# Count matrices of a graph layer, built four nodes at a time with two counts in one PSUM number

**Trace summary.** One profiled execution on the slowest core, in us unless ns is written; L12 is line 12 of the kernel. 1 busy time (PEld: TensorE's weight loads), 2 busy tenths in 40 slices (PEclk: granted clock), 3 DMA queues, 4 the chain that ended last, 5 costly groups with the idle time before them and its releaser, 6 DMA issues.

```text
span 3126.2 us, 67379 instructions
## 1 busy us (share of the span) xinstructions
PE 2693.2 (86%) x25879; PEld 2412.3 (77%) x25880; DVE 1807.8 (58%) x5571; ACT 1349.6 (43%) x2188; POOL 2083.4 (67%) x1905
## 2 busy tenths in 40 slices
PE   2178888888988888889579999999997999999996
PEld 1157767777777777777479999999997999999996
DVE  7678778888898788888545444454541221222222
ACT  2056666766776666767454443444430000000001
POOL 4578878888888778850147776677631777777772
PEclk7589989999999999999589999999998999999998
DMA  4345555554555555543575555555557666666665
GB/s 74 87 117 144 133 127 134 157 140 136 156 143 133 135 136 157 137 126 123 97 229 190 191 187 196 191 173 184 189 187 190 212 203 196 206 201 196 201 197 136
DMA packets 396701, 503.76 MB, mean 161 GB/s; under 512 B 340669, under 2 KB 340733, under 8 KB 371677
## 3 DMA queue, kind: packets, MB, share of 16 engines
q1 hardware_dynamic: 323345, 402.81, 40.5%
q0 software_dynamic: 60416, 93.34, 13.6%
q10 hardware_dynamic: 12616, 3.20, 0.7%
HBM read 362.07 MB, written 137.13 MB: 160 GB/s over the span
## 4 chain that ended last, share of the span: by engine, by line
PE 44%; POOL 20%; DVE 19%; issue 11%; DMA 2%; DVEq 1%; ACT 1%; SPq 1%; POOLq 0%; ACTq 0%
PE psum L1061 25%; POOL arena L1225 17%; PE psum L1043 7%; DVE arena L915 6%; DVE arena L943 4%; PE psum L1076 4%; PE psum L1083 4%; DVE arena L914 3%; DMA arena<-in_edge_attr_dram 1%; DVE arena L927 1%; DVEq L974 1%; PE psum L1096 1%; POOL acc L624 1%; DVE arena L950 1%; PE psum L1028 1%
## 5 line engine op out<-in xcount | busy, mean ns | idle before, releaser
L1225 POOL DMA_INDIRECT arena<-table,srcT x1840 | 1988.3, 1081 | 727.5 <-issue 644.9
L1061 PE MATMUL psum<-arena 125*125 125x193 bf16 (+1 forms) x19200 | 1996.7, 249 | 41.6 <-DMA arena<-counts 23.2
L1061 PEld LDWEIGHTS psum<-arena 125*125 125x125 fp8e4 x19200 | 1859.3, 139 | 181.3 <-DMA arena<-counts 23.6
L1163 ACT ACTIVATE arena<-psum 125x500 fp8e4<-125x500 f32 x1775 | 1153.8, 711 | 766.2 <-PE psum L1043 754.1
L1043 PE MATMUL psum<-arena 128*125 128x500 f16 x1775 | 692.6, 392 | 52.8 <-DVE arena L915 46.0
L915 DVE TENSOR_SCALAR arena<-iota,keyT 128x500 f16<-128x500 f16 x1775 | 616.8, 347 | 0.0
L914 DVE TENSOR_SCALAR arena<-iota,modT 128x125 f16<-128x125 f16 x1775 | 465.4, 262 | 187.4 <-PE psum L1043 178.7
L1043 PEld LDWEIGHTS psum<-arena 128*125 128x125 f16 x1775 | 247.4, 139 | 121.8 <-DVE arena L915 99.1
L927 DVE SCALAR_TENSOR_TENSOR arena<-relT,psum 128x960 bf16<-128x960 f16 x272 | 311.2, 1144 | 49.8 <-PE psum L1148 49.7
L1207 ACT ACTIVATE cneg<-cst 125x1 f32<-125x1 f32 x25 | 5.1, 203 | 702.6 <-DVE arena L1000 702.6
L943 DVE TENSOR_TENSOR arena<-arena 128x650 f32<-128x650 f32 (+1 forms) x334 | 273.7, 820 | 4.2 <-DMA arena<-in_edge_attr_dram 4.1
(11 more groups left out here) (200 smaller groups left out, 964.9 us busy)
## 6 DMA issues: line engine op xcount, KB each, us to landing
arena<-counts SPq DMA_DIRECT2D x121, 1600.0 KB
counts<-arena SPq DMA_DIRECT2D x71, 1600.0 KB
arena<-in_edge_attr_dram SPq DMA_DIRECT2D x166, 320.0 KB
arena<-table,srcT POOLq DMA_INDIRECT x1840
table<-arena SPq DMA_DIRECT2D x8, 1050.0 KB
table<-arena SPq DMA_DIRECT2D x25, 168.0 KB
arena<-table SPq DMA_DIRECT2D x4, 1050.0 KB
arena<-in_x_dram ACTq DMA_DIRECT2D x4, 700.0 KB
```

Of the source, the lines that this page charges most:

```text
L1061: last = pe.matmul(ps_v[n % 2][0:PN, 0:xc], A(slot)[0:PN, j, 0:PN], Xs[0:PN, j, 0:xc], start=(j == 0), stop=(j == J - 1))
L1163: act.activation(A(slot)[0:PN, :, i * SUB:(i + 1) * SUB], ps_b[b % NBANK][0:PN, :].rearrange("p (j r) -> p j r", r=SUB), ACT.Copy, scale=S ...
L1225: pool.indirect_dma_start(out=gbuf(slot)[0:parts, t, :], out_offset=None, in_=tables[k], in_offset=bass.IndirectOffsetOnAxis(ap=idx, axis= ...
```

**Old kernel.**

| What | us |
|---|---|
| median of three runs | 3126.92 (3119.5 to 3129.91) |
| the profiled execution's own time | 3127.74, span 3126.2 |
| PE busy | 2693.2 (86%) |
| PEld busy | 2412.3 (77%) |
| DVE busy | 1807.8 (58%) |
| ACT busy | 1349.6 (43%) |
| POOL busy | 2083.4 (67%) |

**Task.**

```python
# 12500 nodes of 64 features, 200000 edges used, dst ascending
def L0(h, edge, src, dst):                     # x = x + L0(relu(layernorm(x)))
    msg = h[src] + edge
    agg = segment_sum(msg, dst, n)
    y = relu(agg @ W1 + b1) @ W2 + b2
    return batch_norm(y)                       # over the nodes
def conv(x, W, b):                             # degrees with self loops
    return segment_sum((x @ W)[src] * enorm[:, None], dst, n) + b
def L1(h):                                     # x = x + L1(relu(layernorm(x)))
    h = relu(conv(h, W1, b1)); h = GW*h + (1-GW)*h
    return graph_norm(relu(conv(h, W2, b2)))
```

**Patch.** A step takes four nodes instead of five, and a tile 32 steps instead of 25 (the last has one node). One one-hot is multiplied by 1 or 256, by the parity of the node, so that a PSUM number holds the counts of two nodes, and two steps write one bank, interleaved. ScalarE copies a bank once per two steps, as 16-bit integers; the two bytes are then read as fp8 numbers of unit 1/512, and the scale of the result follows. There are six one-hot buffers instead of four. The keys need a third list (the factors), and 18 instead of 14 columns of 128 runs in the setup.

```diff
-SUB = 5
-NSUB = PN // SUB
+SUB = 4
+NSUB = 32
+NAP = 25
...
-NOH = 4
+NOH = 6
...
-SCALE = 16.0
+SCALE = 2.0 ** -9
+ODD = 256.0
...
-                act.append((t + 0.2, "evict", (b, q, i)))
+                if i % 2:
+                    act.append((t + 0.2, "evict", (b, q, i)))
...
-    KC = J * SUB
+    KC = J * SUB // 2
...
             V(dve.scalar_tensor_tensor(out=okay, in0=rel_r, scalar=SUB - 1.0, in1=okay, op0=ALU.is_le, op1=ALU.mult))
+            V(dve.tensor_reduce(mm[:, 3:4], by_run(okay)[:, :, P - 1:P].rearrange("p c e -> p (c e)"), X, ALU.max))
+            V(dve.tensor_tensor(mm[:, 2:3], mm[:, 2:3], mm[:, 3:4], ALU.add))
+            V(dve.tensor_tensor(rel_r, rel_r, okay, ALU.mult))
+            V(dve.tensor_scalar(upper, rel_r, 2.0, None, ALU.is_ge))
+            V(dve.scalar_tensor_tensor(out=odd, in0=upper, scalar=-2.0, in1=rel_r, op0=ALU.mult, op1=ALU.add))
...
-            for mat in (rel_r, src_r1):
+            for mat in (key_r, src_r1, rel_r):
...
-            for tgt in (keyT, modT):
+            for tgt in (keyT, modT, oddT):
...
+                    if tgt is oddT:
+                        dve.tensor_scalar(to, got, ODD - 1.0, 1.0, ALU.mult, ALU.add).then_inc(v_turn, 1)
...
-                    dve.tensor_scalar(ob(v % NOH), iota0[:, 0:PN], modT[:, v:v + 1], None, ALU.is_equal)
+                    dve.tensor_scalar(ob(v % NOH), iota0[:, 0:PN], modT[:, v:v + 1], oddT[:, v:v + 1], ALU.is_equal,
+                                      ALU.mult)
                     dve.tensor_scalar(oh(v % NOH), iota1[:, :], keyT[:, v:v + 1], None,
                                       ALU.is_equal).then_inc(v_oh, 1)
...
-                    if v >= NBANK:
-                        pe.wait_ge(a_ev, v - NBANK + 1)
+                    pair, s = v // 2, v % 2
+                    if s == 0 and pair >= NBANK:
+                        pe.wait_ge(a_ev, pair - NBANK + 1)
...
-                    pe.matmul(ps_b[v % NBANK][0:PN, :], ob(v % NOH), oh(v % NOH), start=True,
+                    to = ps_b[pair % NBANK][0:PN, :].rearrange("p (j s m) -> p j s m", s=2, m=2)[:, :, s, :]
+                    pe.matmul(to, ob(v % NOH), oh(v % NOH).rearrange("p (j m) -> p j m", m=2), start=True,
                               stop=True).then_inc(p_bld, 1)
...
-                    act.activation(A(slot)[0:PN, :, i * SUB:(i + 1) * SUB],
-                                   ps_b[b % NBANK][0:PN, :].rearrange("p (j r) -> p j r", r=SUB), ACT.Copy,
-                                   scale=SCALE, saturate=False).then_inc(a_ev, 1)
+                    act.copy(A2(slot)[0:PN, :, i // 2 * SUB:(i // 2 + 1) * SUB],
+                             ps_b[b // 2 % NBANK][0:PN, :].rearrange("p (j x) -> p j x", x=SUB)).then_inc(a_ev, 1)
```

More of the change, by code:

```diff
@@ L12 @@
 FP8 = mybir.dt.float8e4
+U16 = mybir.dt.uint16
 X = mybir.AxisListType.X
@@ L37 @@
 LAG = 125
-SCALE = 16.0
+SCALE = 2.0 ** -9
+ODD = 256.0
+SEED = 1024
 EPS = 1e-05
@@ L49, in make_plan @@
 def make_plan(k, D, built, groups, with_gather, at0, J, reach):
-    LEAD = NSUB + 6 if k == 0 else 2
-    total = LEAD + D * NSUB + 6
-    start = [LEAD + q * NSUB for q in range(D)]
+    LEAD = NAP + 6 if k == 0 else 2
+    total = LEAD + D * NAP + 6
+    start = [LEAD + q * NAP for q in range(D)]
     pe, act, dve, sp, pool = [], [], [], [], []
@@ L73, in make_plan @@
                 if k == 0:
-                    t = q * NSUB + i + 0.1
+                    t = q * NAP + i * NAP / NSUB + 0.1
                 else:
-                    t = start[q] - 3 * NSUB + 2 + i * (3 * NSUB - 11) / NSUB
+                    t = start[q] - 3 * NAP + 2 + i * (3 * NAP - 11) / NSUB
                 pe.append((t, "bld", b))
-                act.append((t + 0.2, "evict", (b, q, i)))
+                if i % 2:
+                    act.append((t + 0.2, "evict", (b, q, i)))
                 dve.append((t - 3.3, "oh", b))
@@ L83, in make_plan @@
         else:
-            sp.append((start[q] - 3 * NSUB + 0.7, "fetch", q))
-        for i in range(NSUB):
+            sp.append((start[q] - 3 * NAP + 0.7, "fetch", q))
+        for i in range(NAP):
             pe.append((start[q] + i + 0.3, "app", (q, i)))
-        end = start[q] + NSUB - 0.5
+        end = start[q] + NAP - 0.5
         dve.append((end + 1.5, "fold_v", q))
@@ L101, in make_plan @@
     for q in range(D):
-        use.append((start[q] + NSUB + 3.7, "win", q))
+        use.append((start[q] + NAP + 3.7, "win", q))
     use.sort()
@@ L130, in make_plan @@
             act.append((t + 6.4, "hvar", i))
-        t = start[D - 1] + NSUB + 1.3
+        t = start[D - 1] + NAP + 1.3
         dve.append((t, "count", 0))
@@ L157, in make_plan @@
         for q in range(3):
-            sp.append((start[D - 4 + q] + NSUB + 1.0, "fetch2", q))
+            sp.append((start[D - 4 + q] + NAP + 1.0, "fetch2", q))
         t = 0.5
@@ L166, in make_plan @@
         sp = [(t, kind, v) for t, kind, v in sp if kind != "fetch" or v >= 3]
-        sp.append((start[D - 3] + NSUB + 1.0, "xlast", 0))
+        sp.append((start[D - 3] + NAP + 1.0, "xlast", 0))
         dve.append((20.0, "count", 0))
@@ L184, in bass_gnn_preln_kernel @@
     R = (E - G * P * NT) // 2
-    assert N == J * PN and 1 < R <= P and E == G * P * NT + 2 * R and PN == NSUB * SUB
+    assert N == J * PN and 1 < R <= P and E == G * P * NT + 2 * R and (NSUB - 1) * SUB < PN <= NSUB * SUB == P
     NG = G + 1
@@ L188, in bass_gnn_preln_kernel @@
     JC = J // NCH
-    assert J % NCH == 0 and J % 2 == 0 and J % AP_STEP == 0 and J // AP_STEP == NSUB
+    assert J % NCH == 0 and J % 2 == 0 and J % AP_STEP == 0 and J // AP_STEP == NAP
     D0, D1 = DENSE[0], DENSE[1]
@@ L200, in bass_gnn_preln_kernel @@
     SHIFT = RED * NSUB
-    assert KC <= 512 and NROW * P <= E and NC * P <= 2048 and D0 % NA == 2
+    assert 2 * KC <= 512 and NROW * P <= E and NC * P <= 5 * 512 and D0 % NA == 2 and NSUB % 2 == 0
+    assert NBLD - SEED <= 2048 and SUB == 4 and P % NSUB == 0
     pe, act, dve, pool, sp = nc.tensor, nc.scalar, nc.vector, nc.gpsimd, nc.sync
@@ L242, in bass_gnn_preln_kernel @@
         var = arena[:, o_v + J:o_v + 2 * J]
+        w12a = arena[0:F, o_S:o_S + F]
         X1g = arena[:, o_e:o_e + JF]
@@ L248, in bass_gnn_preln_kernel @@
         assert HID == P
+        o_gl = o_hb + JH * PN
+        g_src, g_dst = (arena[:, o_gl + i * NT:o_gl + (i + 1) * NT].bitcast(I32) for i in range(2))
+        g_cur = arena[:, o_gl + 2 * NT:o_gl + 3 * NT]
         lag = arena[0:1, o_v - 512:o_v - 512 + NG]
@@ L251, in bass_gnn_preln_kernel @@
         relT = sb("relT", [P, NT, G], F16)
-        keyT = sb("keyT", [P, NC * P], F16)
-        modT = sb("modT", [P, NC * P], F16)
+        keyT = sb("keyT", [P, NBLD], F16)
+        modT = sb("modT", [P, NBLD], F16)
+        oddT = sb("oddT", [P, NBLD], F16)
         iota1 = sb("iota1", [P, KC], F16)
@@ L261, in bass_gnn_preln_kernel @@
         base = sb("base", [1, NG], I32)
-        iota = sb("iota", [P, P])
         rowid = sb("rowid", [P, 1], I32)
         rowf = sb("rowf", [P, 1])
+        tile_p = sb("tile_p", [P, 2])
         ident = sb("ident", [P, P])
@@ L270, in bass_gnn_preln_kernel @@
         w11 = sb("w11", [F + 1, F])
-        w12 = sb("w12", [F + 1, F])
-        w12a = sb("w12a", [F, F])
         w12b = sb("w12b", [F + 1, F])
@@ L287, in bass_gnn_preln_kernel @@
         cnt = sb("cnt", [P, D1])
[L288 to L291, removed]
         flag = sb("flag", [1, 2], I32)
         bad = sb("bad", [1, 2])
-        g_src = sb("g_src", [P, NT], I32)
-        g_dst = sb("g_dst", [P, NT], I32)
-        g_cur = sb("g_cur", [P, NT])
         psum = ctx.enter_context(nc.psum_tensor("psum", [P, 8, 512], F32))
-        ps_b = [psum[:, i, 0:KC] for i in range(NBANK)]
+        ps_b = [psum[:, i, 0:2 * KC] for i in range(NBANK)]
         ps_v = [psum[:, i, 0:3 * F + 1] for i in (4, 7)]
@@ L306, in bass_gnn_preln_kernel @@
         ps_s = psum[:, 4, :]
-        ps_r = psum[:, 4:8, :]
+        ps_r = psum[:, 3:8, :]
         Xs = arena[:, 0:o_A].bitcast(BF16).rearrange("p (j x) -> p j x", x=XC)
@@ L316, in A, with A2 @@
             return part(o_A, k, n_A).bitcast(FP8).rearrange("p (j d) -> p j d", d=P)
+        def A2(k):
+            return part(o_A, k, n_A).bitcast(U16).rearrange("p (j d) -> p j d", d=P // 2)
         def oh(k):
@@ L448, in bass_gnn_preln_kernel @@
         iota_si = part(o_t, 0, NE).bitcast(I32)
-        assert o_t + 2 * NE + NE // 2 <= o_v
+        key_r = part(o_w, 0, NE)
+        assert NE <= 2 * NB * EG
+        o_r = o_t + 2 * NE + NE // 2
+        iota = arena[:, o_r:o_r + P]
+        run_f = arena[:, o_r + P:o_r + P + 4 * NC].rearrange("p (i c) -> p i c", c=NC)
+        run_i = arena[:, o_r + P + 4 * NC:o_r + P + 5 * NC].bitcast(I32)
+        o_f = o_r + P + 5 * NC
+        first_f = arena[:, o_f:o_f + 3 * NRB].rearrange("p (i c) -> p i c", c=NRB)
+        run_first = arena[:, o_f + 3 * NRB:o_f + 4 * NRB].bitcast(I32)
+        assert o_f + 4 * NRB <= o_v
         def by_run(t):
```

(78 more changed lines are left out.)

**Outcome.** New time over old: 1.0107, so slower.

The changed kernel takes 3157.89 us (3157.29 to 3159.96, six runs) against 3125.8 us before: the ratio is 1.0107, with a 95% interval of 1.0094 to 1.012. It is slower by 32 us.

A forecast was written before the change was run, and what follows sets the result against it. The prediction took VectorE and TensorE together to hold the first pass and TensorE the second. Its sum was 3127 + 25 (first pass) - 40 (second pass) + 30 (setup) = 3142 us, range 3075 to 3210.

The forecast's parts named there:

- The second pass: Second pass, held by TensorE (477 of 480 us): 17 built tiles at 2.5 us less each give 40 us back.
- The setup: Setup, 14 to 18 key rows: 12 more gathers, a longer wait after the last and a third list add 30 us.
- The first pass: First pass, held by VectorE and TensorE together: VectorE's added work less shrinking waits, net -20 to +90 us, taken as +25.
- The added work: First pass on VectorE: 54 tiles add 110 us with a free second operand, up to 220 with 60 ns for it.
- The waits: First pass: VectorE's 159 us of waits for a one-hot buffer shrink to perhaps 30, through lighter TensorE and six buffers.
- The way out to the other side: First pass: free second operand and nearly no buffer waits lose about 20 us, time near 3095 us; faster given 0.32.
- ScalarE's lighter evictions: First pass: ScalarE mostly waits for count matmuls, 440 us, so halving its evictions gains little by itself.

**Why the prediction was right about the direction and half the size.**

The prediction said 3142 us in a range of 3075 to 3210, slower by 15 us; the time is 3158 us, slower by 32. It had three terms: the first pass longer by 25 us, the second shorter by 40, the setup longer by 30. Measured by the traces they are +39, -40 and +35.5. It took the first pass to be held by VectorE and TensorE together; in the changed kernel TensorE's load did not count there.

**The main cause.** In the first pass VectorE makes the one-hots, and of the engines its work alone sets the length of the changed pass. A tile takes 32 steps instead of 25, and the narrower one-hot does not make a step cheaper, because the multiply by 1 or 256 brings a second per-row operand that eats the saving. With that operand and its multiply taken away (the kernel then leaves out the factor, and its counts are wrong), VectorE was busy 99 us less, the first pass took 1288 instead of 1382 us, and the kernel 3064.7 us instead of 3157.9, 2% under the kernel before. The price of this multiply turns a gain of the change into a loss. The setup's 35.5 us, for 18 instead of 14 columns of keys and a third list, are about as large as the whole net loss; they are read from the timeline and were not tried apart.

**The second pass: right.** I said that TensorE holds it and that 17 built tiles would give 2.5 us each, 40 us in all. It fell by 39.6 us, and with every count matmul issued twice 42.4 us came back.

**The setup: right in kind, short by 5 us.** I said 30 us, for 12 more gathers, a longer wait behind them and a third list. I left out what lies before the first gather: the search for each run's first row already took 8.3 us longer. I priced a gather at its 0.94 us, but the gathers start 1.25 us apart, so 12 of them take 15 us instead of 11. The wait for the keys grew by 9.3 us where two sevenths of 23 are 6.6. About 2 us are left behind that, where I had put some 12 on the third list. The errors partly cancel.

**The first pass: the term that was mis-sized.** It was VectorE's added work less waits that shrink: I said -20 to +90 us and took +25. With the 129 us that I took off the waits, +25 means 154 us of added work. Measured are 120 us added and 81 us less idle time, so both parts were too large and their errors partly cancel.

- The added work: I said 110 us with a free operand and 220 with one of 60 ns, and 120 were measured. That this lies in the range is luck: without the operand VectorE was busy only 22 us more than before (1150.6 against 1128.9), not 110. The extra operand cost the 60 ns that I had guessed (325 ns against 265 in the run without it), but I added mean durations, and VectorE's instructions overlap. The timeline of the kernel before shows the starts of five consecutive instructions (start us, us):

```profile
1096.53 0.25 DVE L914 TENSOR_SCALAR arena<-iota,modT 128x125 f16<-128x125 f16 x1
1096.70 0.34 DVE L915 TENSOR_SCALAR arena<-iota,keyT 128x500 f16<-128x500 f16 x1
1096.95 0.25 DVE L914 TENSOR_SCALAR arena<-iota,modT 128x125 f16<-128x125 f16 x1
1097.12 0.34 DVE L915 TENSOR_SCALAR arena<-iota,keyT 128x500 f16<-128x500 f16 x1
1097.38 0.25 DVE L914 TENSOR_SCALAR arena<-iota,modT 128x125 f16<-128x125 f16 x1
```

and of the changed kernel:

```profile
758.97 0.30 DVE L954 TENSOR_SCALAR arena<-iota,modT,oddT 128x125 f16<-128x125 f16 x1
759.20 0.43 DVE L956 TENSOR_SCALAR arena<-iota,keyT 128x200 f16<-128x200 f16 x1
759.38 0.30 DVE L954 TENSOR_SCALAR arena<-iota,modT,oddT 128x125 f16<-128x125 f16 x1
759.60 0.25 DVE L956 TENSOR_SCALAR arena<-iota,keyT 128x200 f16<-128x200 f16 x1
759.78 0.30 DVE L954 TENSOR_SCALAR arena<-iota,modT,oddT 128x125 f16<-128x125 f16 x1
```

  From one step's start to the next it is 0.42 to 0.43 us before and 0.40 to 0.41 after, not the 0.61 and 0.60 us that the durations add up to. The wide one-hot gives back 0.07 us (0.25 to 0.18), the other takes 0.06 more (0.17 to 0.22 or 0.23). With 25 x 0.42 = 10.5 and 32 x 0.41 = 13.1 us, a tile costs VectorE up to 2.6 us more, at most 140 us over 54 tiles; the trace shows 120 us.

- The waits: this step failed most. I let VectorE's 159 us of waits for a free buffer shrink to 30, because TensorE would be lighter and six buffers would give slack. They shrank to 88, and its whole idle time by 81 us instead of by the 129 that I had taken off. The first reason was wrong: with TensorE's count columns put back, the first pass took 1382.3 instead of 1382.0 us, with 77 us of these waits, so the lighter TensorE had shortened nothing. The second was right in kind and too large: with four buffers the changed kernel's first pass took 1537 us and these waits 253 us, so the two more buffers are worth 154 us to it, and still leave 88 us. In the kernel before the same two buffers brought nothing (3125.4 us, against 3120.2 for that kernel measured beside it). What the 88 us that stay wait for in the end is open: they were 83 us with VectorE lighter and 77 with TensorE heavier.

**The way out to the other side.** I said that a free second operand together with buffer waits that nearly vanish would bring the kernel to about 3095 us, 47 us under my forecast. The run without the operand gave 3065, 93 us under the changed kernel, and 83 us of the waits were still there: the operand alone was enough, and it was worth more than I said. That ScalarE's lighter evictions gain little was not tried apart. The traces fit it: the evictions fell from 1154 to 556 us over the whole run, ScalarE's idle time before them grew from 440 to 916 us in the first pass, and TensorE had waited only 2.6 us for them there before.

**What to carry to other kernels.**

Before a step is made narrower on one engine, count what it costs on each engine per step, and multiply by the new number of steps: here the same 0.41 us stood 32 times instead of 25. Price consecutive instructions of an engine by the distance of their starts, not by their durations. A wait for a buffer does not say by itself that buffers are scarce: here two more brought nothing in one kernel and 154 us in the first pass of the other. Test it with the number changed, in the kernel where it is to count, before taking it for a gain.

**What the runs showed of the hardware that I had not expected.**

VectorE starts an instruction while the one before it still shows as running: 0.22 us after the start of one that lasts 0.30. The Trainium skill, "VectorE: DVE Perf Modes", section "The DRAIN you can't avoid", says that the next operation waits for an empty pipe, but that one which is not held starts earlier. Held means, by its section "Two Vector instructions with no wait between them", that an instruction starts only when every earlier one on VectorE has finished. This case's trace agrees with the earlier start, with an overlap of about 0.08 us here.

A second per-row operand with its multiply, on a compare of 125 columns, costs about 60 ns (325 against 265 ns in the run without it). By an estimate from these rows (345 - 278 = 67 ns for 300 columns) that is as much as some 270 columns of the plain compare.

TensorE took 1728 more matmuls in a pass of the same length, and its granted clock, as a mean over the pass, was 0.94 instead of 0.90: the busier TensorE (1180 us against 1093) had the higher clock.
